# A language-model tower on one core: the order of the first embedding gathers, of GpSimd's additions and of VectorE's first norms

**Trace summary.** One profiled execution on the slowest core, in us unless ns is written; L12 is line 12 of the kernel. 1 busy time (PEld: TensorE's weight loads), 2 busy tenths in 40 slices (PEclk: granted clock), 3 DMA queues, 4 the chain that ended last, 5 costly groups with the idle time before them and its releaser, 6 DMA issues.

```text
span 3381.4 us, 32670 instructions
## 1 busy us (share of the span) xinstructions
PE 3001.3 (89%) x9564; PEld 1764.1 (52%) x9564; DVE 2485.6 (74%) x2615; ACT 1624.2 (48%) x2939; POOL 1918.8 (57%) x978
## 2 busy tenths in 40 slices
PE   2699999899799999988999999889999888888788
PEld 1344444587455555864555557645555433333376
DVE  2546544344799997459999965599999499999835
ACT  1331422244577775235666642367777354544322
POOL 6133230000699995008999940199999289898700
PEclk9899999999899999998999999989999999899898
DMA  8423411397022223531222234212222334344252
GB/s 223 75 63 69 89 42 44 134 330 270 22 102 104 104 104 112 201 143 49 100 104 104 104 125 173 103 60 102 104 105 104 110 111 143 110 151 152 76 180 91
DMA packets 139946, 396.31 MB, mean 117 GB/s; under 512 B 15750, under 2 KB 31680, under 8 KB 127424
## 3 DMA queue, kind: packets, MB, share of 16 engines
q1 hardware_dynamic: 130624, 361.45, 30.4%
q0 software_dynamic: 9216, 33.56, 5.0%
HBM read 306.87 MB, written 88.08 MB: 117 GB/s over the span
## 4 chain that ended last, share of the span: by engine, by line
PE 23%; DVE 17%; POOL 9%; issue 8%; ACT 2%; DMA 1%; POOLq 0%; DVEq 0%; SPq 0%; ACTq 0%
DVE l_ps L1994 12%; PE l_ps L1486 12%; POOL l_dBu L1261 6%; DVE l_g L2008 4%; PE l_ps L1456 3%; PE l_ps L1410 3%; PE l_ps L1304 3%; PE l_ps L1367 1%; PE l_ps L1318 1%; POOL l_g L1245 1%; DMA l_w_out_rows<-in_w_out 1%; ACT l_ps L1740 1%; POOL l_s L1253 1%; POOL l_s L1279 0%; ACT L1747 0%
## 5 line engine op out<-in xcount | busy, mean ns | idle before, releaser
L1994 DVE TENSOR_TENSOR_SCAN l_ps<-l_ps,l_dBu 128x512 f32<-128x512 f32 x1024 | 1197.2, 1214 | 20.2 <-ACT l_ps L1740 12.3
L1261 POOL TENSOR_TENSOR l_dBu<-l_s,l_rep 128x2048 f32<-128x2048 f32 x256 | 1168.3, 4564 | 12.8 <-DVE l_ps L1994 12.3
L1456 PE MATMUL l_ps<-l_g,l_ident 128*128 128x512 f32 x1536 | 779.8, 633 | 179.3 <-DVE l_g L2008 178.4
L1740 ACT ACTIVATE l_ps<-l_s,l_cols 128x512 f32<-128x512 f32 x1024 | 684.7, 684 | 395.4 <-DVE l_g L2008 365.0
L2008 DVE TENSOR_TENSOR l_g<-l_ps,l_rep 128x1024 f32<-128x1024 f32 x512 | 626.6, 1224 | 36.6 <-DVE l_ps L1994 0.5
L1318 PE MATMUL l_ps<-l_Th,l_w_in_parts 128*128 128x512 f32 x1536 | 591.9, 442 | 0.1
L1456 PEld LDWEIGHTS l_ps<-l_g,l_ident 128*128 128x128 f32 x1536 | 296.5, 199 | 517.9 <-issue 282.9
L1253 POOL TENSOR_TENSOR l_s<-l_s,shared 128x512 f32<-128x512 f32 x64 | 81.6, 1275 | 647.2 <-DVE l_rep L1969 414.2
L1318 PEld LDWEIGHTS l_ps<-l_Th,l_w_in_parts 128*128 128x128 f32 x1536 | 288.6, 188 | 133.5 <-issue 78.7
L1245 POOL TENSOR_TENSOR l_g<-l_g 128x512 f32<-128x512 f32 x256 | 326.4, 1275 | 36.0 <-DVE l_g L2008 26.8
L1318 PE MATMUL l_ps<-l_Tl,l_w_in_parts 128*128 128x512 f32 x768 | 300.3, 391 | 0.0
(11 more groups left out here) (245 smaller groups left out, 4155.3 us busy)
## 6 DMA issues: line engine op xcount, KB each, us to landing
l_w_in_parts<-w_in_split SPq DMA_DIRECT2D x96, 1024.0 KB, 5.0
l_ring<-in_w_out SPq DMA_DIRECT2D x128, 256.0 KB, 3.1
l_w_out_rows<-in_w_out SPq DMA_DIRECT2D x48, 512.0 KB, 3.7
l_ring<-in_w_in SPq DMA_DIRECT2D x32, 512.0 KB, 5.4
w_in_split<-l_wh SPq DMA_DIRECT2D x32, 512.0 KB, 5.7
w_in_split<-l_wl SPq DMA_DIRECT2D x32, 512.0 KB, 6.8
gates<-l_sg_new SPq DMA_DIRECT2D x64, 256.0 KB, 2.0
l_sg_old<-gates SPq DMA_DIRECT2D x64, 256.0 KB, 2.7
```

Source lines behind the costliest of these rows:

```text
L1261: nc.gpsimd.tensor_tensor(dBu[:, q % 2, :, :], du[:, par, :].unsqueeze(1).to_broadcast([P, 4, BANK]), rep[:, 4 * q:4 * q + 4, :], ALU.mult)\
L1456: ins = nc.tensor.matmul(ps[:, YB, :], ident[:], g[:, p % 4, n, :], start=(at_ == 0 and n == 0), stop=False)
L1740: nc.scalar.activation(ps[:, HB + n % 4, :], delta[:, par, :], ACT.Exp, scale=column(j, A_0 + n))\
L1994: nc.vector.tensor_tensor_scan(ps[:, HB + n % 4, :], ps[:, HB + n % 4, :], dBu[:, (n // 4) % 2, n % 4, :], 0.0, ALU.mult, ALU.add)\
```

**Timings so far.**

| what | value |
|---|---|
| time, median of 3 runs | 3387.78 us (3383.33 to 3388.22) |
| profiled execution, its own time | 3383.23 us |
| its span in the profile | 3381.4 us |
| busy share of the span: TensorE, VectorE, GpSimd, ScalarE | 89%, 74%, 57%, 48% |
| first gather of chunk 0 issued | 8.75 us |
| first VectorE operation on an embedded block | 43.37 us |
| product with `w_down` of chunk 0 begins | 69.46 us |
| gathers of chunk 1 begin | 71.59 us |
| VectorE adds the up product to block 0 of chunk 0 (first use of what `up_base` made) | 138.18 us |
| VectorE begins chunk 1's embedding | 172.28 us |

**Computes.**

```python
h = _L0_tok_ref(x, W, b)          # four-token contexts: b + sum over k of Wt[k][context_k]
h = h + _L0_attn_ref(_layernorm(h), ...)   # down to 128, two passes of a gated state-space block, up to 1024
h = h + _L0_ffn_ref(_layernorm(h), ...)    # 1024x1024 product plus top-2 of 8 low-rank experts
h = h + _L1_attn_ref(_layernorm(h), ...)   # layer 1: scan over 16 states of 2048 channels
h = h + _L1_ffn_ref(_layernorm(h), ...)

def _L0_tok_ref(idx, W, b):
    ...
    Wt = W.T.reshape(order, vocab + 1, vocab)
    logits = b
    for k in range(order):        # order = 4
        logits = logits + Wt[k][x[..., k]]
    return logits
```

**Modification.** Chunk 0's gathers go by pairs of blocks (all four gathers of blocks 0 and 1, then those of blocks 2 and 3) and no longer by all four blocks together. Chunk 1's sixteen gathers follow directly, in pairs too, where they were a pair and two single blocks. GpSimd's additions for chunk 0 come behind all of them. VectorE does bias, mean and variance of two blocks, and then the two norms. Chunks 2 and 3 keep their order.

```diff
-            gathers(0, range(4))
+            for c in range(2):
+                gathers(c, (0, 1))
+                gathers(c, (2, 3))
             pool.wait_ge(s_w, 16 * 11)
             for c in range(CHUNKS):
                 for tt in range(4):
                     up_base(c, tt)
-                if c + 1 < CHUNKS:
+                if 2 <= c + 1 < CHUNKS:
                     gathers(c + 1, (0, 1))
                     gathers(c + 1, (2,))
                     gathers(c + 1, (3,))
...
-            def embed(c, tt):
+            def embed_sum(c, tt):
 
                 h = H[:, c % 2]
                 dve.wait_ge(s_emb[tt], (c + 1) * ORDER * 16)
                 step.link(tt_(h[:, tt, :], h[:, tt, :], tok_b[:], ALU.add))
                 mean_var(tt, h)
-                normalise(tt, c * 8 + tt + 1, h, XA[:, tt, :])
+
+            def embed_norm(c, tt):
+
+                normalise(tt, c * 8 + tt + 1, H[:, c % 2], XA[:, tt, :])
+
+            def embed(c, tt):
+
+                embed_sum(c, tt)
+                embed_norm(c, tt)
...
-            for tt in range(4):
-                embed(0, tt)
+            for tt in (0, 2):
+                embed_sum(0, tt)
+                embed_sum(0, tt + 1)
+                embed_norm(0, tt)
+                embed_norm(0, tt + 1)
```

**After the run.** Change in run time: +0.36%.

The changed kernel takes 3398.32 us (median of 7 runs, 3395.99 to 3401.47), the kernel before in the same session 3383.93 us (7 runs, 3382.76 to 3389.2). The ratio is 1.0036, 95% interval 1.0027 to 1.0045: the change costs 0.36%, some 12 us.

The account below looks back on a forecast made before the run. After the last gather lands, VectorE was taken as the limit in the first 140 us. 2 us won before w_down's product and 4 us lost in pass 2 gave 2 us more in all: 3389 us, range 3380 to 3397 us.

Parts of the forecast that it names:

- VectorE's norms are no longer held: First stage, before w_down: with GpSimd's additions later, norms cost 0.8 us; three had paid for the hold, 6.3 us.
- w_down's product starts at about 67.4 us, 2 us won: End of the first stage: TensorE starts the product with w_down at about 67.4 us, against 69.46 before.
- the landing of the second pair: Chunk 0's gathers of blocks 2 and 3: first ones out at about 31 us, landed only at about 59 us.
- I expect two such [holds], 4 us lost: Second state-space pass, 117 to 126 us: GpSimd's additions hold two of VectorE's five 1.23 us products, up to 2.1 us each.
- the end of chunk 1's gathers: Sixteen gathers beside 5.6 MB of weight loads end at 100 to 108 us; GpSimd's additions then take 19 us or more.
- The strongest way to the other side: Gathers end by 98 us, additions fit between the passes' products, second pair lands at 56 us: 3382 us; no separate chance.

**Why the prediction was right in its mechanisms and wrong in the sum.**

The prediction gave 3389 us, with a change within 0.2% as the likeliest case; measured were 3398.32 us, 0.36% slower than the kernel before. That is above the upper end of the range (3397 us), and a change to slower by over 0.2% had been given a chance of 0.26.

**The main cause, outright.** The change takes a hold away and pays for it twice. With the gathers by four blocks in turn and GpSimd's additions right behind the last norm, where VectorE waits for TensorE, the kernel is 11.2 us faster than before (ratio 0.9967). Gathers by pairs cost 14.6 us on top of that (ratio 1.0010 with the same early additions), and 10.8 us with late additions (1.0036 against 1.0004). Additions that come late, under pass 2, cost 12.5 us with four in turn (1.0004 against 0.9967) and 8.8 us with pairs (1.0036 against 1.0010). The win less both costs is the 12 us lost. Each ratio is known to about 0.1%, some 3.4 us. The traces, one of each kernel, give the same terms in other sizes. By the time at which VectorE first adds the up product, 5.5 us are won, the pairs cost 8.4 us (with early additions) or 14.9 us (with late ones), and late additions cost 12.2 us (with pairs) or 5.7 us (with four in turn). So it is shown that both cost time, but each size only to several us, and not which is the larger.

**The forecast's terms against the trace.** VectorE first adds the up product 15.15 us later than before (153.33 us against 138.18). That is 2.29 us at the start of the product with `w_down` (forecast: 2 won), less 1.68 because that product took 7.11 us and not 8.79 (not in the forecast), 9.69 in VectorE's stretch of pass 2 (forecast: 4 lost) and 4.85 between these stretches (forecast: nothing).

**Right: VectorE's norms are no longer held.** The forecast was that a norm goes from 2.9 us back to 0.8; two take 1.50 us. In the kernel before, an addition of GpSimd with both operands in SBUF was under way. The Trainium skill, page "GPSIMD Engine Reference", section 1 "Specifications", says that GpSimd's SBUF interfaces are shared with VectorE, with contention where VectorE's instruction has two SBUF inputs or runs in a two-port mode. The trace agrees for two inputs: products with two SBUF inputs took up to 3.25 us beside additions, and the two with one input in PSUM took 1.27 us together, as they did without. The norm itself reads one tensor from SBUF, beside one mean and one deviation per row, and was held all the same; whether it ran in a two-port mode no run here shows.

**Wrong in size: "w_down's product starts at about 67.4 us, 2 us won".** It started at 71.75 us, 2.3 us later than before. The step that failed is the landing of the second pair, put at 59 us: it landed at about 63.4. Its first gathers went out at 33.10 us and not at 31, and its first step took 8.1 us (33.10 to 41.22) and not 6.3; the other steps took 6.3 to 6.6. The 8.4 us from the landing to the product were nearly as forecast (4.7 and 3.9 us, which from 59 us give 67.6 and not 67.4). All four blocks in turn had the last gather landed at 52.1 us, because while one block's transfer is on its way the other three have theirs (2.5 us per gather against 3.1). The product needs all four blocks, so the first pair's early landing (34.9 us, where the first block came at 43.4) bought nothing. With four in turn and free norms the product starts at 60.3 to 60.8 us. I compared the pairs with the kernel before and not with this, and so took 2 us for what the free norms are worth; they and VectorE's new order are worth 9 us. An estimate from the rows splits this: 6.3 us for three norms of 2.9 us that now take 0.8, and 2.4 us for four waits of 0.60 us for ScalarE's deviation, which the second block's sum now fills. No run tested the new order alone.

**Right in kind, wrong in size: "I expect two such [holds], 4 us lost".** The additions came at 117.9 us, not at 100 to 108, exactly where pass 2's products began (118.97 to 127.88 us in the kernel before, where the forecast read 117 to 126). Six of VectorE's operations were lengthened: the small product from 0.68 to 4.14 us and five large ones from 6.1 to 14.7 us in all. That is 12.1 us of holds, of which about 2.3 fell into a wait for TensorE that the kernel before had anyway. VectorE's stretch took 28.10 us instead of 18.41, 9.7 us lost on the path, where the forecast had 4. The step that failed is the end of chunk 1's gathers, "slowed by 5.6 MB of weights" and put at 100 to 108 us. At the forecast's own 3.1 us per gather, sixteen gathers that begin at 53 us already end at about 103 (an estimate), which leaves 5 us for the loads; but a single gather step waited 15.15 us beside them, and chunk 1's gathers began at 58.87 us. With the large weights loaded later the same step waited 2.70 us, the additions began at 108.5 us, the products that began before they ended at 129.5 us were held and the later ones not, and the kernel was 7 us faster than the changed one (ratio 1.0015). The Trainium skill, page "DMA: Bandwidth & Descriptors", section "Queues, rings and completion order", says that a DMA engine takes turns between the queue rows that have work, a packet at a time. The traces show the slowing and that it goes with the loads, but not the turns themselves.

**The proof that the place of the additions is what holds pass 2.** With one wait more, which sets the additions behind pass 2's last product and changes nothing else, the stretch takes 18.60 us and the kernel is 8.8 us faster than the changed one (ratio 1.0010); with the additions ahead of chunk 1's gathers, it takes 18.41 us.

**Left out of the sum: TensorE's clock.** At the start of pass 2 four matmuls took 3.64 us and not 1.98, and the up product 8.54 and not 7.10; the granted clock from 108 to 110 us was 0.60 and not 1.00, and from 130 to 160 us 0.68 and not 0.87. These two make 3.1 of the 4.85 us that the path lost outside pass 2's held stretch after the product with `w_down`; three shorter rows of TensorE at each pass's end are 1.8 us longer in all (2.13 to 2.54, 3.43 to 3.78 and 1.88 to 2.93 us). It isn't simply a result of the holds: with pass 2's products not held the up product took 9.84 us (additions after pass 2), 10.17 (four in turn, additions early) and 7.11 (pairs, additions early), and with them held 7.10 (four in turn, additions late). What places these lower stretches stays open; no run here moved them alone.

**The strongest way to the other side** was that the gathers end early enough for the additions to fit between the passes. It didn't happen even with the large loads out of the way: the additions began at 108.5 us then and overlapped pass 2.

The times and the traces agree only within some us. In the profiled run of the fastest kernel (four in turn, additions early) layer 1 begins 5.9 us sooner than in that of the kernel before, its whole span is 2.6 us shorter, and its timed runs are 11.2 us faster. That profiled run was one of its slower ones (3380.57 us, median 3374.88), and that of the kernel before one of the faster ones (3383.23 us). No run here shows what sets the executions of one kernel apart.

**What to carry to other kernels.**

Work that is off the path has a price by where it lands: before moving it, list what the other engine runs at the new time and which of those instructions share its memory interface, and prefer a stretch in which that engine waits. For chains of dependent transfers, interleave as many chains as the consumer needs together; finishing half of them early is worth nothing if the next step needs all. Judge each part of a bundled change against the others' best case and not only against the kernel before: here parts that win 11 us together were hidden under two parts that each cost about as much.

**What I had not expected of the hardware.**

- GpSimd's and VectorE's instructions on the shared interface went one for one: from 129 to 142 us each engine began one every 3.3 us, VectorE's products of 1.23 us took up to 3.25 us, most of GpSimd's additions of 2.34 us took 3.2 to 3.3 us, and both engines read as fully busy. The hold goes both ways: in the kernel before, VectorE's sum begun at 53.90 us took its usual 1.21 us, and the addition begun at 54.06 us took 3.26 and not 2.34. A long row is not a slow instruction, and a busy share hides the hold.
- A small product of 16 partitions and 512 elements, 0.68 us alone, took 4.14 us. By the trace it began at 117.24 us and ended at 121.38, and the addition beside it ran from 117.90 to 120.83 us: the hold goes by what the other engine is doing and not by the size of what is held.
- Eleven us of gather latency were decided by the interleaving alone: 16 gathers took from 8.75 to about 52.1 us in turns of four and from 8.89 to about 63.4 us in pairs.
- The granted clock doesn't always show what TensorE's pace does: the product with `w_down` took 8.79 us in the kernel before and 7.11 in the changed one, while the granted clock read 1.00 in both. With pairs and early additions it took 9.14 us, and there the granted clock was 0.50 to 74 us and 1.00 from 76, for a product that began at 71.82.
